# The limit on the squared decay moves from VectorE to GpSimd in a gated linear recurrence with a mixture of experts behind it

## What was changed

The function `clip` leaves VectorE's program and enters GpSimd's, with the same operation on the same tile and the same semaphores. GpSimd does it in step s between `rstd2(d)` and `rstd1`. VectorE had it behind the statistics of that step (and, in the first two steps, behind the first norm).

```diff
@@ GpSimd
+                def clip(g):
+
+                    pool.wait_ge(r_a2, g + 1)
+                    pool.tensor_scalar(a2_t[g % 2][:], a2_t[g % 2][:], 1.0, -1.0, ALU.min, ALU.mult).then_inc(r_m, 1)
+
                 pool.wait_ge(s_one, 6)
                 for s in range(LAST + 1):
                     a, _, _, d, _ = stages(s)
...
                     if d is not None:
                         rstd2(d)
+                    if 1 <= s <= NG:
+                        clip(s - 1)
                     if s < ON_DVE:
                         rstd1(s)
                     if ON_DVE <= s + 1 < NG:
@@ VectorE
-                def clip(g):
-
-                    dve.wait_ge(r_a2, g + 1)
-                    dve.tensor_scalar(a2_t[g % 2][:], a2_t[g % 2][:], 1.0, -1.0, ALU.min, ALU.mult).then_inc(r_m, 1)
-
...
                     if s == NG:
                         chosen.number()
-                    clip(c_)
                     bits(n[2], n[3])
```

## The computation

```python
x = x @ W_in + b_in
gate_x = jax.nn.sigmoid(x @ W_gx + b_gx)
gate_a = jax.nn.sigmoid(x @ W_ga + b_ga)
log_a = -8.0 * gate_a * jax.nn.softplus(a_param)
a = jnp.exp(log_a)
scale = jnp.sqrt(1.0 - jnp.exp(2.0 * log_a))
xg = gate_x * x
def step(h, inp):
    xt, at, st = inp
    h = at * h + st * xt
    return (h, h)
_, h = jax.lax.scan(step, init, xs, reverse=False)
return h @ W_out + b_out
...
x = x + gb * _L0_ffn_ref(h, L0_ffn_gate_w, L0_ffn_w1, L0_ffn_w2)
```

## Baseline

| | |
|---|---|
| median of 3 runs | 1068.23 us (1065.79 to 1068.26) |
| the profiled execution | 1069.36 us, span 1067.6 us |
| busy, whole span | PE 1039.5 us (97%), DVE 724.0 us (68%), ACT 791.4 us (74%), POOL 463.1 us (43%) |
| busy, 60 to 90 us | PE 27.50, DVE 23.88, ACT 20.40, POOL 11.41 of 30.00 us |
| busy, 200 to 240 us | PE 39.93, DVE 36.71, ACT 32.29, POOL 11.26 of 40.00 us |
| the limit on VectorE (L1330) | 16 times, median 661 ns, starts from 28.8 to 276.4 us |

### One profiled run, no edit

One profiled execution on the slowest core, in us unless ns is written; L12 is line 12 of the kernel. 1 busy time (PEld: TensorE's weight loads), 2 busy tenths in 40 slices (PEclk: granted clock), 3 DMA queues, 4 the chain that ended last, 5 costly groups with the idle time before them and its releaser, 6 DMA issues.

```text
span 1067.6 us, 18685 instructions
## 1 busy us (share of the span) xinstructions
PE 1039.5 (97%) x6942; PEld 922.5 (86%) x6942; DVE 724.0 (68%) x1620; ACT 791.4 (74%) x1238; POOL 463.1 (43%) x422
## 2 busy tenths in 40 slices
PE   7989999999998999999999999999999999999998
PEld 6778888888877888899999999999999999998897
DVE  4678999988978888975455665455555454547646
ACT  3758888889577878777777776777776677777773
POOL 1034333223344444456544445554445555444474
PEclk8999999999999999999999999999999999999999
DMA  8055876443237554456333424545235343266863
GB/s 262 0 131 152 233 198 149 113 98 80 61 115 133 128 151 120 120 137 154 55 57 80 121 41 93 142 94 144 49 81 142 65 115 70 51 204 190 280 175 123
DMA packets 96890, 130.84 MB, mean 123 GB/s; under 512 B 17312, under 2 KB 82464, under 8 KB 95776
## 3 DMA queue, kind: packets, MB, share of 16 engines
q1 hardware_dynamic: 62960, 84.11, 24.6%
q0 software_dynamic: 33024, 44.75, 23.3%
q10 hardware_dynamic: 816, 0.79, 0.2%
HBM read 78.96 MB, written 42.27 MB: 114 GB/s over the span
## 4 chain that ended last, share of the span: by engine, by line
PE 81%; DVE 8%; ACT 6%; issue 4%; DMA 1%; SPq 0%; POOL 0%; DVEq 0%; ACTq 0%; POOLq 0%
PE psum L1970 32%; PE psum L1940 29%; PE psum L1758 8%; PE psum L1866 4%; PE psum L1914 2%; PE psum L1777 2%; PE psum L1888 1%; DVE st L1244 1%; PE psum L431 1%; DVE w_raw L1500 1%; DVE hs L1308 1%; DMA ga_col<-in_L_attn_b_ga 1%; DVE hit L217 1%; DVE x L1320 1%; ACT tx L1081 1%
## 5 line engine op out<-in xcount | busy, mean ns | idle before, releaser
L1970 PE MATMUL psum<-xT,w 128*128 128x512 f32 x1536 | 365.0, 395 | 1.9 <-DVE xT L1537 1.3
L1940 PE MATMUL psum<-w,hidT 128*128 128x256 f32 x3072 | 358.8, 277 | 1.3 <-DVE hidT L1550 1.3
L1940 PEld LDWEIGHTS psum<-w,hidT 128*128 128x128 f32 x3072 | 355.6, 188 | 3.7 <-DVE hidT L1550 1.7
L963 POOL DMA_INDIRECT ffn_rows<-rows_y,idx_cur x120 | 218.7, 1823 | 303.4 <-issue 247.5
L1970 PEld LDWEIGHTS psum<-xT,w 128*128 128x128 f32 x1536 | 284.3, 188 | 62.9 <-DVE xT L1537 1.7
L1550 DVE TENSOR_TENSOR hidT<-hf,hidT 128x512 fp32r<-128x512 f32 x256 | 176.1, 692 | 191.0 <-ACT hidT L1221 190.8
L1217 ACT ACTIVATE hf<-psum 128x512 f32<-128x512 f32 x256 | 152.9, 597 | 74.7 <-PE psum L1970 54.4
L1221 ACT ACTIVATE hidT<-hf 128x512 fp32r<-128x512 f32 x256 | 161.8, 632 | 8.1
L453 POOL DMA_INDIRECT rows_in<-x_rows,idx_cur x128 | 131.1, 1025 | 83.0 <-DVE idx_cur L424 47.3
L1119 ACT ACTIVATE rows_y<-psum,g_cur 128x256 f32<-128x256 f32 x124 | 51.9, 470 | 86.7 <-PE psum L1940 86.7
L413 DVE TENSOR_TENSOR place<-row_id,slot_u 128x1024 bf16<-128x1024 bf16 x64 | 76.3, 1222 | 1.1
(11 more groups left out here) (208 smaller groups left out, 1223.4 us busy)
## 6 DMA issues: line engine op xcount, KB each, us to landing
w_raw<-in_L_ffn_w SPq DMA_DIRECT2D x30, 1024.0 KB, 6.0
x_rows<-x SPq DMA_DIRECT2D x16, 516.0 KB, 3.8
x_buf<-in_L_attn_x SPq DMA_DIRECT2D x16, 512.0 KB, 5.8
ffn_rows<-scratch SPq DMA_DIRECT2D x8, 1024.0 KB, 8.2
x_buf<-bias_bc POOLq DMA_DIRECT2D x16, 512.0 KB, 7.8
scratch<-x_rows SPq DMA_DIRECT2D x12, 512.0 KB, 7.7
out_x<-scratch SPq DMA_DIRECT2D x12, 512.0 KB, 7.8
w_raw<-ffn_rows SPq DMA_DIRECT2D x12, 512.0 KB, 6.2
```

The lines of the kernel that those rows point to most:

```text
L963: pool.indirect_dma_start(acc_dram[b], bass.IndirectOffsetOnAxis(ap=idx_cur[u % 4][:, t:t + 1], axis=0), rows_y[u % 2][:, t, :], None, com ...
L1940: ins = pe.matmul(y_tile(u, t), hidT[qs][:, k, t * P:(t + 1) * P], w2_s[n % 2][qm][:, k, :], start=(x_ == 0), stop=(x_ == len(terms) - 1))
L1970: ins = pe.matmul(h_bank(u, m), w1_s[n % 2][qs][:, k, m * P:(m + 1) * P], xT[qm][:, k, :], start=(x_ == 0), stop=(x_ == len(terms) - 1))
```

## Measured

The edit cost 2.9% of the run time.

The kernel became slower: 1098.36 us (1097.08 to 1099.13) against 1067.45 us (1065.79 to 1068.26), a ratio of 1.029 with a 95% interval of 1.0273 to 1.0308. The profiled execution has a span of 1096.3 us.

A forecast was written before the change was run, and what follows sets the result against it. The prediction took TensorE to set the pace where the change acts; from 1068.2 us it subtracted 2.5 us for shorter TensorE waits and added 1.5 us for steps 3 and 4, giving 1067.2 us, range 1063.0 to 1071.5.

The forecast's parts named there:

- The price of the limit on GpSimd: Limit instruction on GpSimd: estimated 1.2 us, with 0.9 us as lower bound from a memset and a read added.
- two reasons for a long limit: GpSimd's limit could take 3.3 us by sharing access to memory with VectorE or by a slow two-operation form.
- The room in the late steps: Between second norm's root on GpSimd and ScalarE's square root, held by its table load: 2.4 us, so 1.2 us fits.
- A slack that was deducted: In TensorE's order, 0.4 us taken off the square root's 0.9 us lateness in each of some 14 steps.
- case for a slow limit: Limit of 3.3 us on GpSimd, square root 0.9 us late, early steps 3 us more: about 1077 us; slower had chance 0.15.
- The early steps: Steps 3 and 4: limit delays the first norm's root, VectorE's normalisation and TensorE's rows; about 1.5 us lost together.
- The last step: At the last step VectorE is the late one, so relieving it gains perhaps 0.5 us.
- What VectorE was relieved of: VectorE loses 0.66 us a step; credited 2.5 us: about 2 from small sums' waits for counts, 0.5 at the last step.
- The chances: Whole kernel: 0.23 faster by over 0.3%, 0.62 within 0.3%, 0.15 slower.

## Looking back

### Why the prediction was wrong

The main cause of the slowdown: GpSimd takes 3.64 us for the limit where VectorE took 0.66 us, and it stands in GpSimd's order in front of and behind work that others wait for. The change made the kernel 1.029 times as long, 1098.36 us for 1067.45 us. With the first 512 of 1,024 elements on GpSimd and the rest on VectorE, at the same places, the instruction took 1.93 us and the kernel 1073.53 us. With GpSimd's limit from the fifth step on only, and VectorE's before, the kernel took 1083.14 us: 15.7 us of the loss come from there on, through ScalarE's square root, which comes late. The other 15.2 us come with the first four steps, for the greater part through the root for the first norm, which stands behind the limit: with that root put ahead of the limit in these steps, the kernel took 1086.47 us. Part of this second half is TensorE's lower granted clock behind the longer waits, an estimated 5 us within the first four steps.

- **The price of the limit on GpSimd was the step that failed.** The prediction took 1.2 us, from a memset of 2,048 elements in 1.80 us, "with a read added". Measured are 3.64 us. A memset says little on an operation that reads and computes: with one operation instead of two the same instruction took 2.77 us, with half the elements 1.93 us. From 1.93 and 3.64 us follow some 3.3 ns per element and 0.2 us besides; the memset had 0.9 ns per element. The Trainium skill, GPSIMD Engine Reference, section 4.1 (Engine selection), advises VectorE for elementwise work and calls one-input work on GpSimd roughly line-rate; here the trace disagrees, with 3.64 us on GpSimd for 0.66 us on VectorE, and the measurement decides.
- **The length does not come from sharing memory with VectorE.** The prediction named two reasons for a long limit. Shared access to memory is not it: in the first step of the changed kernel VectorE stood idle during the whole limit, waiting for the root behind it, and the limit took 3.65 us; in the late steps, with VectorE busy, it took 3.64 us, and only in steps 5 to 7 somewhat more, 3.90 us. The second operation is 0.87 us of it; the other 2.77 us came with one operation too.

```profile
25.72 3.65 POOL L925 TENSOR_SCALAR a_t<-a_t 128x1024 f32<-128x1024 f32 x1 [13.48 <-ACT a_t L1072]
...
30.84 1.38 DVE L1271 TENSOR_SCALAR z<-x_buf,mv,rs 128x256 f32<-128x256 f32 x4 [7.89 <-POOL rs L893]
```

- **The room in the late steps was read rightly, and the time it gives is sharp.** The prediction found 2.4 us between the second norm's root and the square root, which a table load holds. A late step (steps 9 to 16) is 15.82 us long at 1.93 us of limit, 16.32 us at 2.77 us and 17.20 us at 3.64 us. From the last two the room is 2.3 us (2.77 - 0.49, 3.64 - 1.37, against the 15.83 us of before), and beyond it every microsecond of the instruction is one of the step. The limit moved ahead of the second norm's root took the same 3.64 us and gave steps of 15.74 us, because the root was no longer late.
- **A slack that was deducted was not there.** The prediction's case for a slow limit took 0.4 us off each late step for slack in TensorE's order, and put the time at about 1077 us for a limit of 3.3 us. In steps 9 to 16 the changed kernel has no such gift: the limit is 1.3 us longer than the room, and a step is 1.37 us longer. The chain that sets their pace is limit, square root, table load, the two halves of the rows on ScalarE and VectorE, scan, statistics, second root, and the limit again, 17.24 us from one limit to the next. From the fifth to the ninth step the loss was smaller, 1.0 us a step; in all, steps 5 to 16 cost 13.5 us more.
- **The early steps were mis-sized.** The prediction charged 1.5 us for the third and fourth step together and nothing for the first two. Measured from gate product to gate product, the first two lost 4.6 us and the third and fourth 8.0 us, 12.6 us in all. It had the right mechanism: with the first norm's root put ahead of the limit in these steps, 10.7 of the 12.6 us came back. Not all of that is the 3.64 us in a row: VectorE waited 6.01 us for the root in the third step and TensorE 4.77 us for the rows, and behind such waits TensorE ran at a lower granted clock, 0.83 of full speed between 30 and 60 us for 0.98 before. Sixteen products of the modulation took 6.09 us there for 3.72 us. Of the 12.6 us, 5.2 us are TensorE's products of these steps taking longer (71.36 us for 66.18 us) and 7.4 us its longer waits; the split is an estimate, since the ends of matmuls are modelled. The prediction had no term for the clock.
- **The last step had the wrong sign.** The prediction credited a gain of 0.5 us there, because VectorE is the late one. But VectorE's lateness is what hurts: it finishes the choice of rows first, so the second norm's statistics are late, their root on GpSimd is late, and the limit stands behind that root. The square root waited 4.15 us in this step. The stretch lost 5.4 us, all of which the limit ahead of that root gave back (32.02 us before, 37.45 us with the change, 32.02 us then).
- **What VectorE was relieved of was worth little.** The prediction credited 2.5 us, 2 us of them for the small sums' wait for VectorE's counts. That wait did go, from 2.9 to 0.3 us, in the kernel with the limit ahead of the second norm's root; a late step was then 15.74 us long for 15.83 us, and steps 5 to 16 together gained 1.2 us. TensorE had been busy for 39.93 of 40 us between 200 and 240 us before, so that there was little to gain. With the change itself the wait grew to 6.0 us: VectorE's operation ahead of each of these counts took 0.65 to 0.71 us for 0.16 us where it ran behind the start of GpSimd's limit.
- The chances failed with the price: faster and slower were weighed by a 1.2 us instruction, while 3.3 us, named as the strongest other case, was near the measured value. The 1077 us given for that case were still 21 us short of the measured 1098.36 us, by the early steps, the slack and the last step above.

Two things stay open. A kernel with the limit on GpSimd ahead of both roots from the fifth step on, and on VectorE before, was not run; its late steps would be expected at the 15.74 us measured here. And why GpSimd needs 2.77 us for 1,024 elements with a single operation, no run shows.

### What to carry to other kernels

Before an operation goes to another engine, find a row of the same kind of operation on that engine; a memset is no stand-in for a tensor operation with a read, and if there is none, ask at which length the plan breaks, here 2.3 us in the late steps, and weigh the change by whether the instruction can be longer. An in-order engine with a low busy share still has tight places: look at what stands behind the new instruction as well as at what waits for it. And run the same reading over the first and last steps of a pipeline, whose order differs; they made more than half of this loss.

### What the runs showed of the hardware

GpSimd's limit took 3.63 to 3.65 us, except in steps 5 to 7, where it took 3.90 us. There VectorE was at work on the signs and sizes of the modulation's rows. On the timeline of the changed kernel, in the fifth step:

```profile
110.78 3.90 POOL L925 TENSOR_SCALAR a_t<-a_t 128x1024 f32<-128x1024 f32 x1
...
111.21 1.14 DVE L1361 SCALAR_TENSOR_TENSOR ga_bc<-scratch 128x256 f32<-128x256 f32 x1
...
112.39 0.42 DVE L1365 TENSOR_TENSOR bias_bc<-ga_bc,bout_bc 128x256 f32<-128x256 f32 x1
```

The first VectorE operation took 1.14 us, for 0.42 us in the same step of the kernel before. The Trainium skill, GPSIMD Engine Reference, section 8 (Key points), says that GpSimd shares its interfaces to SBUF with VectorE, with contention when VectorE runs in a two-port mode or has two inputs in SBUF; this row with its two operands in SBUF agrees. But the slowing does not last as long as the limit: the next VectorE operation, also with two operands in SBUF and inside the same limit, took its usual 0.42 us.

The search's `cand` operation shows the same. Begun 0.3 to 0.4 us behind the start of a limit it took 0.65 to 0.71 us, and begun 1.9 us behind it (the limit ahead of the second root, limit at 177.71 us, `cand` at 179.62 us) 0.16 us. So these VectorE operations lost 0.5 to 0.7 us near the start of a GpSimd limit, and in its middle nothing; what holds them there no run shows.

The second arithmetic operation within one GpSimd instruction had a price of its own, 0.87 us in 1,024 elements (3.64 us less 2.77 us).
